# A fifth buffer for the routed row tiles, and the second attention's preparation inside its own program, x by batch

### What is the reference?

```python
x = x + L0_ffn(L0_cond(x, cond))                 # both parts of layer 0
# L1_cond, the part that the change touches most:
scale, shift = split(cond @ W_emb + b_emb)
xn  = rms_norm(x, g_norm) * (1 + scale) + shift
q, k, v = split(xn @ W_qkv)                      # 16 heads of 32
q, k = rms_norm(q, g_q), rms_norm(k, g_k)
o = softmax(q @ k.T / sqrt(32)) @ v
x = x + L1_ffn(o + o @ W_out)
```

### Which lines change?

Two parts. In the routed experts `ZB` joins the row buffers, so the load of tile i reuses the buffer of tile i-5. The piece of weights stored behind a landed scatter stays the same (piece m behind the landing of scatter m); the load of the fifth tile needs no scatter any more.

In the second attention the preparation block is gone. Its work stands in the program's own streams; x is loaded in eight parts, one per batch, each with its own semaphore; batch 0's squares and root come first, those of batches 1 to 7 and the split of W_out (step `others`) stand behind batch 0's v1. W_emb is loaded ahead of W_qkv. The staging buffers are the still unused XTh and XTl (the attention's output) for W_emb and two parts of W_qkv, QK for the third, V[1] for W_out.

```diff
@@ batches
-    walk([(m,) for m in pre + values], opening, b1=b0, b2=b0)
+    walk([(m,) for m in pre + values] + [("others",)], opening, b1=b0, b2=b0)
     walk([("nat", s) for s in range(c.slots)] + [("shift",)], opening, b1=b0)
+    walk([("all_set",)], opening, b2=b0)
@@ layer0_routed
         ZB = sb("ZB", [P, ROW], F32)
+        XS = XS + [ZB[:, :]]
+        RING = len(XS)
...
-                    if i >= 4:
-                        sp.wait_ge(added, 16 * (i - 3))
+                    if i >= RING:
+                        sp.wait_ge(added, 16 * (i - RING + 1))
...
-                    if 0 <= i - 4 < pieces.n:
-                        piece_store(i - 4)
-                        if i - 2 < pieces.n:
-                            piece_load(i - 2)
+                    m = i - RING
+                    if 0 <= m < pieces.n:
+                        piece_store(m)
+                        if m + 2 < pieces.n:
+                            piece_load(m + 2)
@@ layer1_attention, SP
+                sp.dma_start(cn, cond).then_inc(p_in, 16)
...
+                load_x(0)
+                for i in range(2):
+                    load_w(4 + i, emb[i], w_emb[:, i * T0:(i + 1) * T0])
+                for i in range(2):
+                    load_w(i, ws[i], w_qkv[:, i * T0:(i + 1) * T0])
...
+                load_w(2, ws[2], w_qkv[:, 2 * T0:3 * T0])
+                for b in range(1, NB):
+                    load_x(b)
+                load_w(3, ws[3], w_out)
@@ layer1_attention, PE
+                pe.wait_ge(vec_set, 2)
+                emb_products(0)
...
+                def after_x(n, uses):
+                    x_turned(n, uses, 1)
+                    if n.first:
+                        emb_products(1)
...
                 def project(n, uses, t, j):
+                    if n.first and t == 0:
+                        pe.wait_ge(w_lo, j + 1)
@@ layer1_attention, ACT
+                def others(n):
+                    for b in range(1, NB):
+                        squares(b)
+                    w_split(3)
+                    act.wait_ge(var_set, 4)
+                    nc.scalar.activation(rstd[:, 2:NT], rstd[:, 2:NT], ACT.Sqrt).then_inc(rstd_set, 1)
+                squares(0)
+                act.wait_ge(var_set, 2)
+                nc.scalar.activation(rstd[:, 0:2], rstd[:, 0:2], ACT.Sqrt).then_inc(rstd_set, 1)
+                for i in range(3):
+                    w_split(i)
+                act.wait_ge(mod_step, 4)
@@ layer1_attention, DVE
+                def others(n):
+                    w_split(3)
+                    variance(2, NT, 2)
...
                 def modulate(n, uses, u):
                     uses.take()
+                    if n.first and u == 0:
+                        modulation()
+                        for i in range(3):
+                            w_split(i)
+                        dve.wait_ge(ones_set, 3)
                     dve.wait_ge(xn_hi, 2 * n.idx + u + 1)
```

More of the change, by code:

```diff
@@ L830, in layer0_routed @@
         placed, tabled, scattered, pads = sem("placed"), sem("tabled"), sem("scattered"), sem("pads")
-        x_in = [sem(f"x_in{i}") for i in range(4)]
+        x_in = [sem(f"x_in{i}") for i in range(5)]
         x_turned, x_out = sem("x_turned"), sem("x_out")
@@ L950, in turn_x @@
                 def turn_x(i):
-                    pe.wait_ge(x_in[i % 4], 16 * (i // 4 + 1))
+                    pe.wait_ge(x_in[i % RING], 16 * (i // RING + 1))
                     if i >= 1:
@@ new lines, in layer1_attention @@
+        spare = [half[:, :, :].rearrange("p k s -> p (k s)").bitcast(F32)[:, 4 * i * T0:4 * (i + 1) * T0].rearrange("p (k f) -> p k f", k=KF)
+                 for half in (g.XTh, g.XTl) for i in range(2)]
+        emb = spare[0:2]
+        ws = spare[2:4] + [QK[:, :, :, :].rearrange("p a b f -> p (a b) f"),
+                           a.V[1][:, :, :, :].rearrange("p t h d -> p (t h d)").rearrange("p (k f) -> p k f", k=KF)]
+        high = [wqh[:, :, i * T0:(i + 1) * T0] for i in range(3)] + [woh[:, :, :]]
@@ L1299, in layer1_attention @@
+        low = [wql[:, :, i * T0:(i + 1) * T0] for i in range(3)] + [wol[:, :, :]]
+        cn = a.CS[0:NB, 0:2, :].rearrange("b a f -> b (a f)")
+        vrow = a.CS[0:3 * KF, 2, 0:P]
+        condT, vec = sb("condT", [P, KF, NB], F32), sb("vec", [P, 3, KF], F32)
         pre = ("xs", "xt0", "xt1", "q0", "k0", "q1", "k1", "square0", "sum0", "square1", "sum1", "norm", "root", "scale", "qk")
@@ L1327, in _, with emb_products @@
             def _(pe):
+                def emb_products(i):
+                    pe.wait_ge(q_in[4 + i], 16)
+                    for o in range(KF):
+                        for k in range(KF):
+                            mm = nc.tensor.matmul(a.bt[1][:, (i * KF + o) * NB:(i * KF + o + 1) * NB],
+                                                  emb[i][:, k, o * P:(o + 1) * P], condT[:, k, :],
+                                                  start=(k == 0), stop=(k == KF - 1))
+                    mm.then_inc(emb_made, 1)
+                pe.wait_ge(p_in, 16 * 3)
+                for k in range(KF):
+                    mm = nc.tensor.transpose(a.bt[0][:, k * NB:(k + 1) * NB], cn[:, k * P:(k + 1) * P], g.ident[0:NB, 0:NB])
+                mm = nc.tensor.transpose(a.bt[0][:, KF * NB:KF * NB + 3 * KF], vrow, g.ident[0:3 * KF, 0:3 * KF])
+                mm.then_inc(turned, 1)
+                pe.wait_ge(vec_set, 2)
+                emb_products(0)
                 def x_turned(n, uses, u):
@@ L1386, in _, with squares, w_split @@
             def _(act):
+                def squares(b):
+                    act.wait_ge(x_in[b], 16)
+                    for t in (2 * b, 2 * b + 1):
+                        if t >= 4:
+                            act.wait_ge(squared, t - 3)
+                        nc.scalar.activation(a.EX[t % 4][:, :], g.x1[:, t, :], ACT.Square,
+                                             accum_out=rstd[:, t:t + 1]).then_inc(squared, 1)
+                def w_split(i):
+                    act.wait_ge(q_in[i], 16)
+                    nc.scalar.activation(high[i], ws[i], ACT.Copy, scale=WS).then_inc(w_hi, 1)
+                def others(n):
[10 more added lines that the diff above has]
+                act.wait_ge(mod_step, 4)
                 def square(n, t):
```

161 lines of the change are left out of this document (59 added, 102 removed).

### What did one profiled run look like?

The page is one execution under the profiler, slowest core; times in us unless marked ns, Lnnn a source line. Parts: engine busy times, 40 slices in busy tenths (PEclk is TensorE's granted clock), DMA queues, the critical chain, the costliest instruction groups (busy, mean ns, idle before and its releaser), DMA issues. The chain is left out here.

```text
span 2116.5 us, 32410 instructions
## 1 busy us (share of the span) xinstructions
PE 1676.8 (79%) x10550; PEld 978.2 (46%) x10550; DVE 1079.2 (51%) x1990; ACT 620.5 (29%) x1133; POOL 275.1 (13%) x343
## 2 busy tenths in 40 slices
PE   5888888885028888916677778779799999999998
PEld 1223223221015545614234444335577777777776
DVE  5455555552534443313445555555465656656655
ACT  0333333443343333232143333434011112112111
POOL 3111111100732222220111111100000000000000
PEclk7899999997569999965679899899799999999999
DMA  4122222102877776450111111101570000000000
GB/s 150 46 56 56 55 55 55 40 11 63 302 233 181 166 190 158 83 180 36 30 41 31 41 40 40 40 18 34 94 140 11 11 10 0 10 10 0 10 10 10
DMA packets 154181, 145.28 MB, mean 69 GB/s; under 512 B 80204, under 2 KB 116832, under 8 KB 154040
## 3 DMA queue, kind: packets, MB, share of 16 engines
q1 hardware_dynamic: 137704, 109.83, 19.1%
q0 software_dynamic: 15632, 34.30, 7.4%
q10 hardware_dynamic: 768, 0.13, 0.0%
HBM read 61.17 MB, written 41.56 MB: 49 GB/s over the span
## 5 line engine op out<-in xcount | busy, mean ns | idle before, releaser
L1694 PE MATMUL d_bank<-XTh,d_wgu 128*128 (+1 forms) x1408 | 245.2, 274 | 0.0
L1773 ACT ACTIVATE d_SG<-d_bank 128x256 f32<-128x256 f32 x264 | 101.4, 384 | 380.6 <-PE d_bank L1694 301.7
L300 DVE TENSOR_REDUCE a_NM<-a_bn 128x1 f32<-128x512 f32 x256 | 163.5, 686 | 84.1 <-PE a_bn L214 80.6
L1832 DVE SCALAR_TENSOR_TENSOR d_HF<-d_bank,d_SG 128x256 f32<-128x256 f32 x264 | 112.2, 425 | 172.8 <-ACT d_SG L1773 154.4
L1694 PE MATMUL d_bank<-XTl,d_wgu 128*128 (+1 forms) x704 | 192.6, 274 | 0.0
L282 ACT ACTIVATE a_EX<-a_bt 128x512 f32<-128x512 f32 x256 | 143.9, 596 | 149.8 <-PE a_bt L233 149.4
L1694 PEld LDWEIGHTS d_bank<-XTh,d_wgu 128*128 128x128 f16 x1408 | 138.3, 98 | 17.2
L251 PE MATMUL a_bc<-a_EX,a_V 128*64 128x512 f32 x512 | 142.8, 637 | 0.0
L214 PE MATMUL a_bn<-a_B,a_A 97*128 97x512 f16 x256 | 99.9, 422 | 45.4 <-DVE a_NM L300 28.5
L956 PE MATMUL b_TX<-identh,R 128*128 128x128 f16 x312 | 24.7, 224 | 117.8 <-DVE b_wdl L1124 90.2
L1839 DVE TENSOR_TENSOR d_H_l<-d_HF,d_H_h 128x256 f16<-128x256 f32 x264 | 112.4, 426 | 9.0
(11 more groups left out here) (296 smaller groups left out, 3324.4 us busy)
## 6 DMA issues: line engine op xcount, KB each, us to landing
R<-slot_rows SPq DMA_DIRECT2D x39, 264.0 KB, 3.0
b_stage<-in_L_ffn_w_gate SPq DMA_DIRECT2D x8, 704.0 KB, 7.2
b_stage<-in_L_ffn_w_up SPq DMA_DIRECT2D x8, 704.0 KB, 7.5
a_xb<-in_x SPq DMA_DIRECT2D x8, 512.0 KB, 3.7
a_A<-a_H SPq DMA_DIRECT2D x64, 64.0 KB, 2.9
a_B<-a_H POOLq DMA_DIRECT2D x64, 64.0 KB, 2.7
a_CT<-a_CS SPq DMA_DIRECT2D x32, 128.0 KB
b_stage<-in_L_ffn_w_down SPq DMA_DIRECT2D x8, 512.0 KB, 5.5
```

Of the source, the lines that this page charges most:

```text
L300: self.nc.vector.tensor_reduce(self.NM[:, s * cols:(s + 1) * cols], self.bn[s % 2][:, :].rearrange("p (k n) -> p k n", k=cols), AX, ALU.ma ...
L1694: mm = MM(b[:, w * CH:(w + 1) * CH], wgu[:, f, w, KF * s + k, :], X[m][:, k, toks], start=(w == 0 and k == 0 and i == 0), stop=(k == KF - ...
L1773: nc.scalar.activation(SG[k % 3][:, :], GU[(f + 3) % 4][:, 0:CH], ACT.Silu, scale=1.0 / WS).then_inc(silu, 1)
L1832: V.scalar_tensor_tensor(out=HF[:, :], in0=b[:, CH:2 * CH], scalar=1.0 / WS, in1=SG[k % 3][:, :], op0=ALU.mult, op1=ALU.mult).then_inc(mul ...
```

### How fast was the old version?

| | |
|---|---|
| median of 3 runs | 2120.12 us (2104.62 to 2127.55) |
| profiled execution | 2118.32 us, span 2116.5 us |
| mean granted TensorE clock | 0.898 |
| PE busy | 1676.8 us (79%) |
| DVE busy | 1079.2 us (51%) |
| ACT busy | 620.5 us (29%) |
| POOL busy | 275.1 us (13%) |
| DMA, mean over the span | 69 GB/s |

### What was expected?

The prediction took the scatter's round trip to bound most of the routed loop and a serial preparation chain to delay the second attention. Gains of 24.3 and 4.3 us, 28.6 together, gave 2089.7, or 2091 as median; range 2078 to 2107.

### Faster or slower?

The edit saved 1.0% of the run time.

| | before | after |
|---|---|---|
| median | 2117.75 us (4 runs, 2104.62 to 2127.55) | 2093.36 us (4 runs, 2088.70 to 2097.55) |
| ratio | 1 | 0.9896, 95% interval 0.9858 to 0.9934 |
| span of the profiled execution | 2116.5 us | 2095.4 us |

The change is 24.4 us faster by the medians and 21.1 by the two spans. First where the 21.1 us lie, from the starts of four instructions: PE's first transposes of rows, the second attention's first load, DVE's first maximum of the scores, the end.

What follows compares the result with a forecast made beforehand.

Steps and rivals of the forecast that it cites:

- The sum: Whole kernel: 24.3 us from the preparation plus 4.3 from the fifth buffer, 28.6 us saved, giving a median of 2091.
- The preparation: Second attention before its first projection: that projection comes 24.8 us earlier; net of `others`, the stage gains 24.3 us.
- `others`: Second attention: deferred squares and W_out's split nearly hidden behind q and k's copies; DVE ready 0.5 us late for the maxima.
- The fifth buffer: Routed loop: another row buffer gains 4.3 us, bounds 0 and 27.2, since scatter round trips still bind most tiles.
- the 27.2 us: Routed loop between 641.4 and 829.1: PE's own idle, all before the transposes of the next rows.
- part (a): Routed loop: time regained where POOL started scatters later than the landing because DVE was late; 3.5 us kept of 5.6.
- part (b): Routed loop when the pieces end: PE's last wait for rows, 0.3 us, and a little lead; 0.8 us gained.
- What would show it: Signs in both stages: first projection at 31 to 35 us, PE's row wait still 15 to 25 us, POOL starting on landings.
- The rows were the bound: Rival, routed loop: scatters follow PE rather than hold it, so 27.2 us return; 2069 on the median's scale; 10%.
- Late loads: Rival, second attention's preparation: W_emb lands 13.7 us after its issue, adding 7.7 us; 2099; 14%.
- `others` not covered: Rival, second attention: squares and W_out's split hold DVE's maxima for the 13 us; 2104; 9%.
- Half clock: Rival, routed loop: long waits drop PE to half clock at 15 or more tiles, losing 30 us; 2121 or more; 5%.

Runs made afterwards that it cites:

- e2: The kernel before with the second attention's new preparation alone, four row buffers kept: ratio 0.9895 (0.9870 to 0.9921).
- e9: The changed kernel with eight more squares of row tiles on ACT in step `others`, results unused: one run without a ratio, preparation 73.4 us.
- e1: The kernel before with the fifth row buffer alone: 2116.76 us against 2113.43, ratio 1.0013 (0.9999 to 1.0026).
- e5: The changed kernel with odd tiles' scatters to a second table, two in flight, that table not added to the output: 2089.20 us, ratio 0.9868.
- e6: As e5, with two tables, but four row buffers: 2097.68 us, ratio 0.9917 (0.9890 to 0.9943).
- e3: The changed kernel with the 25 pieces of weights spread over tiles 1 to 34 in place of 1 to 25: ratio 0.9853 (0.9825 to 0.9880).
- e7: As e3, pieces spread over 34 tiles, but with four row buffers: ratio 0.9891 (0.9868 to 0.9913).
- e11: The changed kernel itself run once more, for a second profile and a closer time: ratio 0.9884 (0.9862 to 0.9905).
- e12: The changed kernel with pieces over 34 tiles, two W_qkv low halves before the modulation, and two scatter tables, the second added to x: 2071.56 us, ratio 0.9786.

### Why was the prediction right, point by point?

- **The sum.** 2091 was forecast and 2093.36 measured, in the forecast's own range. By the medians 24.4 us came of the 28.6 that were due; what is missing is about the buffer's term. In the profiled execution 21.1 came: the preparation gave 1 more than its term, the buffer 5.6 less, and 2.9 went into stretches that the change doesn't touch (+1.8 and +1.1).
- **The preparation: 24.3 forecast, 25.2 measured; alone (e2) 25.3 in the profile, 24.3 in the time.** In t: x of batch 0 4.8 (forecast 4.8), W_emb's first half 7.6 (7.7), second product done 23.0 (23.7), the three low halves done 30.4 (31.1), first projection 31.7 (32.7). The row of the old loads gave the two landings on the path to 0.1 us. The products took 6.97 and 6.83 at clock 0.50, as carried over. The parts of W_qkv, off the path, came at 12.9, 15.6 and 20.8 instead of 13.5, 16.4 and 19.3; the third was issued only at 10.6, behind SP's eight small loads.
- **`others`.** The cover was put at 0.5 us short and measured at 0.1 us over (e9). The 0.5 us came all the same, but from the scores: they follow the first projection by 37.93 us, where the earlier trace rows have 37.38.
- **The fifth buffer: the step that failed.** Its term was 4.3 us of gain, and measured were 1.3 of loss in the profile, -0.2 to +5.5 of loss in e1's time, and no difference by the stages' means (306.6 over five profiles with the buffer, 307.0 and 305.3 without). The mechanism was right: the scatter's way there and back sets the tile's time, POOL starts on landings, and the 27.2 us don't return (e1, e5). Its part (a) was that late starts saved are time saved. About 3 us of them were saved (6.4 in the change's own profile), but the trips, taken as fixed, were longer by as much; why is open. They differ by 7 us a loop from run to run, so the term was below what one profile can show. Its part (b), 0.8, no run measures by itself. The sum of waits of one run was read as if the rest of that run would stand still.
- **What would show it.** The first projection between 31 and 35 (31.7), the product near 24 (23.0), the maximum within 1 us (0.64), POOL on landings: so it was. "PE's wait for rows still 15 to 25 us" was not: it is 0. The text had said that PE waits one tile later, and then looked for the wait in the old place; it stood at gate-and-up and at the turning.
- **The rivals.** *The rows were the bound* is out: their wait went and the stage stayed. *Late loads* is out: 7.6. *`others` not covered* was missed by 0.1 us (e9). *Half clock*: the clock in the piece stretch is 0.99, PE's longest wait 2.9 us.

### To carry to other kernels

A wait names what came last, not what sets the pace: where the producer and the consumer both start on the landing of one transfer, another buffer moves the wait to the next semaphore, and the buffer showed a gain only with a shorter chain (two tables, e5 against e6) and, less surely, with quick turns in between (e3 against e7). A preparation block that ends in a meeting of all engines can be costed to a microsecond from its own rows, if each engine's queue is walked through in the new order; whatever it leaves idle (DVE ahead of the modulation) is the next gain. Terms smaller than the run-to-run spread of a transfer under load belong in the range, not in the sum.

### What did the runs show of the hardware that was not expected?

- The same scatter, 128 rows of 2 KB, took 7.5 to 7.9 us in the mean, from POOL's start to SP's next row load, beside the pieces (DMA share 0.73 to 0.75), single ones in before 6.0 to 9.4, and the mean of a loop moved by 0.3 us between executions of the same loop (five buffers, pieces on tiles 1 to 25).
- The first transposes of rows came between 608.6 (e7) and 617.0 (the change) with the same instructions ahead of them, 8.4 us apart. In e11 the DMA share is 0.98 to 1.04 in each 10 us from 550 to 600 (a transfer counts where it starts, so a share can pass 1), where the experts' weights are loaded; that this is the cause is not shown.
- In e5 the second copy of x, 4 MB issued beside the first at 7 us, put the first attention's first scores from 30.94 to 44.20 us: in the order of the code a transfer that nobody waits for there stood ahead of the small copies that PE waits for. Cleared at the end of that stage instead (e12), the table cost nothing that the profile shows: the first transposes came at 614.07.
- An addition of 128 x 512 float32 took 1.26 to 1.27 us on POOL in 13 of e12's 14 cases (3.2 in one; the rows above include it and the waits between them) and 0.69 on DVE, 1.8 times. The Trainium skill, page "Trainium Architecture — The Big Picture", section "The five engines, in one table", has POOL at half DVE's speed for such work; the trace agrees, with 1.27 against 0.69.
